# Time mix of an RWKV layer: carried sums moved by a maximum of a value with itself, and rows of x loaded one turn sooner

## What was changed

The two copies of 128x2 values between `ab` and `carry` become a maximum of the value with itself, which gives the same value from two sources. And `load(2)` is put ahead of the loop of the SyncE queue, so that the turn p of that loop asks for the rows of turn p+2 in place of p+1, ahead of its stores of z.

```diff
@@ sync, the SyncE queue
         for r in range(3):
             again(r)
+        load(2)
         for p in range(1, NS + 1):
-            if p + 1 < NS:
-                load(p + 1)
+            if p + 2 < NS:
+                load(p + 2)
             for r in range(4 * p - 4, 4 * p):
                 e.wait_ge(S.res.h, S.res.b + 2 * r + 2)
                 e.dma_start(out=z_rows[r], in_=M.xr[:, r % 3, :]).then_inc(zst[r % 3].up(16), 16)
@@ vector, wkv(q, dt)
-            v.tensor_copy(ab[:, :, 0:1], M.carry[:, dt, :].unsqueeze(2)).then_inc(S.rl.up(), 1)
+            last = M.carry[:, dt, :].unsqueeze(2)
+            v.tensor_max(ab[:, :, 0:1], last, last).then_inc(S.rl.up(), 1)
@@
             if q % 4 == 3:
                 v.memset(M.carry[:, dt, :], 0.0).then_inc(S.ob.up(), 1)
             else:
-                v.tensor_copy(M.carry[:, dt, :].unsqueeze(2), ab[:, :, 512:513]).then_inc(S.ob.up(), 1)
+                v.tensor_max(last, ab[:, :, 512:513], ab[:, :, 512:513]).then_inc(S.ob.up(), 1)
```

## The program it belongs to

```python
xn = layer_norm(_layernorm(x), ln1_w, ln1_b)
lx = time_shift(xn)
k = (xn * time_mix_k + lx * (1.0 - time_mix_k)) @ w_key
v = (xn * time_mix_v + lx * (1.0 - time_mix_v)) @ w_value
r = (xn * time_mix_r + lx * (1.0 - time_mix_r)) @ w_recept
# wkv: with a_t = e^-w a_(t-1) + e^k_t v_t  and  b_t = e^-w b_(t-1) + e^k_t,
#      out_t = (a_(t-1) + e^(u+k_t) v_t) / (b_(t-1) + e^(u+k_t))
out = wkv(exp(time_decay), time_first, k, v)
x = x + out * sigmoid(r) @ w_output
```

## The kernel as it stood

| | |
|---|---|
| median of the timed runs | 4907.13 us |
| profiled execution | 4899.35 us, span 4897.8 us |
| PE, DVE, ACT, POOL busy, whole span | 80%, 50%, 48%, 17% |
| time mix | about the first 790 us of the span |
| DVE busy in 40 slices of 122 us, the first seven | 5 8 8 8 8 8 4 |
| TensorE matmul busy in them | 3 7 7 6 7 7 6 |
| TensorE idle before V matmuls, for DVE `d1n` | 44.0 us in 23 waits, 100 to 790 us |
| DVE idle before the statistics, for rows of x | 43.4 us in 5 waits, 100 to 790 us |
| the memset of 128x2 in L296 | 60 ns each |
| fourth turn (memset in L296): first `d1n` to the end of the last scan | 339.34 to 379.01 us |
| fifth turn (copy in L298): the same | 427.57 to 468.43 us |

### Its profile

One profiled execution on the slowest core, in us unless ns is written; L12 is line 12 of the kernel. 1 busy time (PEld: TensorE's weight loads), 2 busy tenths in 40 slices (PEclk: granted clock), 3 DMA queues, 4 the chain that ended last, 5 costly groups with the idle time before them and its releaser, 6 DMA issues.

```text
span 4897.8 us, 63978 instructions; the slowest of 8 cores (4878.7 to 4897.8 us)
## 1 busy us (share of the span) xinstructions
PE 3935.3 (80%) x19456; PEld 1663.7 (34%) x19456; DVE 2424.9 (50%) x3917; ACT 2369.0 (48%) x3378; POOL 832.9 (17%) x638
## 2 busy tenths in 40 slices
PE   3776776999969995688869699975878999648886
PEld 1332332444434442233324333322333333213333
DVE  5888884556522332555533334453333444446653
ACT  3454443454520000444422599963328999434443
POOL 3545453000000223011100001130000111200111
PEclk9888997999989997788979699987888999769888
DMA  6111218622254657323220300016121000532222
GB/s 134 52 52 67 89 48 180 164 104 87 86 153 170 214 211 164 109 106 109 73 95 1 87 1 1 1 30 160 69 53 36 1 1 1 115 116 88 104 90 91
DMA packets 144442, 430.08 MB, mean 88 GB/s; under 512 B 18160, under 2 KB 18160, under 8 KB 144112
## 3 DMA queue, kind: packets, MB, share of 16 engines
q1 hardware_dynamic: 113008, 369.34, 21.6%
q0 software_dynamic: 31104, 56.64, 7.5%
HBM read 339.80 MB, written 125.83 MB: 95 GB/s over the span
## 4 chain that ended last, share of the span: by engine, by line
PE 61%; DVE 14%; issue 9%; DMA 7%; ACT 6%; SPq 2%; POOL 1%; DVEq 0%; ACTq 0%; POOLq 0%
PE FpK L889 9%; PE FpK L921 9%; PE L1DpoR L1644 4%; PE L0DpoR L1644 4%; PE L1Dpsc L1609 4%; PE L0Dpsc L1609 4%; PE L0pQ L1392 2%; PE L1pQ L1392 2%; PE FpR L904 2%; PE GpG L1199 2%; PE HpG L1199 2%; PE L1DpoD L1644 1%; PE L0DpoD L1644 1%; PE GpG L1222 1%; PE HpK L1211 1%
## 5 line engine op out<-in xcount | busy, mean ns | idle before, releaser
L1551 ACT ACTIVATE Lptb<-L0Dpsc 128x1024 bf16<-128x1024 f32 x544 | 506.5, 1078 | 71.3 <-PE L0Dpsc L1602 56.8
L1551 ACT ACTIVATE Lptb<-L1Dpsc 128x1024 bf16<-128x1024 f32 x544 | 506.4, 1079 | 68.9 <-PE L1Dpsc L1602 55.3
L921 PE MATMUL FpK<-Ffv,Factc 128*128 128x512 bf16 x2048 | 443.7, 380 | 37.1 <-DMA Factc<-actT 37.1
L889 PE MATMUL FpK<-Fmixk,Ffk 128*128 128x512 bf16 x2048 | 458.7, 387 | 1.8 <-DVE Fmixk L733 1.8
L1587 POOL TENSOR_TENSOR Losum<-Losum,Lodg 128x1024 bf16<-128x1024 bf16 x64 | 125.5, 1961 | 1043.0 <-DVE Lodg L1498 1043.0
L748 DVE TENSOR_TENSOR Factb<-Frelu 128x512 bf16<-128x512 f32 x256 | 174.9, 690 | 246.4 <-ACT Frelu L821 246.4
L921 PEld LDWEIGHTS FpK<-Ffv,Factc 128*128 128x128 bf16 x2048 | 200.7, 98 | 280.1 <-issue 39.6
L889 PEld LDWEIGHTS FpK<-Fmixk,Ffk 128*128 128x128 bf16 x2048 | 203.6, 100 | 252.6 <-issue 20.6
L821 ACT ACTIVATE Frelu<-FpK 128x512 f32<-128x512 f32 x256 | 152.1, 597 | 258.0 <-PE FpK L889 199.5
L1644 PE MATMUL L0DpoR<-Lptb,Lvres 128*65 128x512 bf16 x768 | 238.3, 392 | 0.3 <-ACT Lptb L1551 0.3
L1644 PE MATMUL L1DpoR<-Lptb,Lvres 128*65 128x512 bf16 x768 | 238.3, 392 | 0.3 <-ACT Lptb L1551 0.3
(11 more groups left out here) (258 smaller groups left out, 7114.4 us busy)
## 6 DMA issues: line engine op xcount, KB each, us to landing
actT<-Factb SPq DMA_DIRECT2D x64, 512.0 KB, 2.7
Factc<-actT SPq DMA_DIRECT2D x8, 4096.0 KB, 16.8
Axt<-x_in SPq DMA_DIRECT2D x32, 512.0 KB, 8.0
Axr<-x_in SPq DMA_DIRECT2D x32, 512.0 KB, 4.4
z_scr<-Axr SPq DMA_DIRECT2D x32, 512.0 KB, 3.2
Fxt<-z_scr SPq DMA_DIRECT2D x32, 512.0 KB, 6.7
Fzc<-z_scr SPq DMA_DIRECT2D x32, 512.0 KB, 6.0
Fxr<-x_in SPq DMA_DIRECT2D x32, 512.0 KB, 10.6
```

What stands on the lines that cost most here:

```text
L889: ins = t.matmul(pK[n % 4][:], M.fk[:, ct, ft * 128:ft * 128 + 128], M.mixk[:, ct, :], start=(ct == 0), stop=(ct == 7))
L921: ins = t.matmul(pK[n % 4][:], M.actc[:, pr, ft // 4, at:at + 128], M.fv[:, ft, nh * 512:nh * 512 + 512], start=(ft == 0), stop=(ft == 31))
L1551: a.activation(M.ptb[:, n % 3].rearrange("p a q -> p (a q)"), psc[n % 2][:].rearrange("p a q -> p (a q)"), AF.Exp).then_inc(S.pt.up(), 1)
```

## Forecast, written ahead of the run

The prediction took VectorE to set the pace of the time mix, the first 790 us or so, the only part that can change. 4907 less 32 us for the loads and 12 us for the copies gave 4863 us, between 4830 and 4890.

## Measured

Run time went down by 0.58%.

The changed kernel takes 4876.66 us (median) against 4907.13 us: ratio 0.9942, 95% interval 0.9922 to 0.9961. That is 0.6% faster, within the 2% to which the forecast gave 0.91. The profiled execution took 4875.7 us, with a span of 4874.1 us. The forecast was 4863 us in a range of 4830 to 4890.

The account below looks back on a forecast made before the run.

Parts of the forecast that it names:

- The load's gain: Time mix, turn's end: x rows land before VectorE needs them; gain 6 to 7 us a turn, limited by first V sum.
- 32 forecast: Time mix: earlier x loads save 6 to 7 us in each of some five turns, 32 us of 43 us waiting.
- The 12 us for the moves: Carried-sum copies on VectorE, 87 us busy, mostly waiting for GpSimd: replacing them gives about 1.5 us in eight turns, 12 us.
- price a maximum like a memset: Carried-sum copies on VectorE: a memset of the same 128x2 takes 0.06 us, so most of their 87 us is waiting.
- named only as a rival: Two-source moves also wait for GpSimd and x loads land late: all given back, near 4915 us; over 2% slower 0.01.
- the 1.5 us a turn: Recurrence: gain per turn from replacing copies, after the fourth turn, one copy already a memset, took 39.7 us, the fifth 40.9.
- the wait moves on to the scans: Recurrence: waiting for GpSimd comes back elsewhere; in the fourth turn the scan takes 2.37 us in place of 1.28.
- The strongest chance on the far side: Recurrence tiles: a scan ahead of GpSimd's product gives about 4.2 us a tile, some 4800 us; faster by over 2%: 0.08.

## Afterwards

### Why the prediction was right in its direction and its limits, and where it missed

**The main cause of the outcome.** The kernel became 30.5 us faster because the rows of x for the statistics are loaded before the turn's z rows are stored. Before, VectorE stood 43.4 us in five turns until they landed. With the earlier loads alone, and the carried sums still moved by copies, the ratio to the kernel before was 0.9949 (0.9929 to 0.9968), two executions of 4877.15 and 4879.21 us against 4876.66 us for the whole change. With the two-source moves alone, and the loads where they were, it was 1.0007 (0.9996 to 1.0018).

**The load's gain is smaller than the wait: the limit right, the size in part by luck.** The forecast said that the next recurrence also needs TensorE's first V sum, so that a turn gives back 6 to 7 us, less than VectorE waits for the rows. The limit is what the trace shows: from the last z to the next d1n all turns now take 16.02 us, TensorE's 14.06 us for the 64 matmuls of r and the first k and v sums behind them setting it, and VectorE stands 5.16 us for that V sum.

```profile
468.89 14.06 PE L543 MATMUL ApR<-Amixr,Awr 128*128 128x512 bf16 x64
```

The five turns save 8.8, 8.5, 7.7, 6.0 and 5.6 us, 36.7 in all against 32 forecast (slowest core before against slowest core after). In the turn that was read, the wait for the rows was 11.04 us and the gain 6.0, since 5.16 us of waiting for V stayed. The other four waits were shorter, 6.1 to 9.2 us, and by the same rule would have given only 1 to 4 us each. They gave more because on this core the mixed r inputs ahead of the statistics had taken 9.95 to 11.59 us in those turns, so that the wait ahead of the statistics did not show how late the rows were. (After the change they take 5.38 us in most turns, and one turn with 9.95 us has the same 16.02 us from the last z to the next d1n.) Why the r mixes were longer no run isolates. On core 4, where they took 5.4 to 6.1 us, the five waits sum to 53.8 us and the gain to 28.8.

Of the 36.7 us 3.2 go back, since the recurrence then starts right behind TensorE and ScalarE and meets their gaps in its fourth tile (0.79 us of waiting for e^k in turn 5). Turn 8 begins 33.2 us sooner on these two cores and 29.5 us in the mean of the eight, near the 32 forecast. The mean of the eight spans is 24.4 us shorter; where the other 5 us went after the time mix stays open.

**The 12 us for the moves: missed.** The forecast saw that the moves' time is mostly waiting for GpSimd, and still gave them 12 us of their 87 us of busy time; they gave nothing. The step that failed was to price a maximum like a memset, at almost nothing. That a two-source operation also waits for GpSimd was named only as a rival, together with loads that land late, and they did not land late. A maximum of 128x2 values with itself, both sources in SBUF, took 1139 ns where the copy took 1146, because it waits for GpSimd as the copy does: in a tile of the fifth turn it ends at 431.15 us and GpSimd's denominator sum at 431.13, and the copy before the change ended at 453.82 with the sum at 453.80. The fourth turn of the kernel before, from which the 1.5 us a turn were read, has a memset there, which has no source, and so could not speak for a maximum. The reading itself was also high: the two turns differ by 40.9 - 39.7 = 1.2 us, and of the eight turns two, the fourth and the eighth, have the memset already, so that the same rule gives 7 us and not 12. With GpSimd's denominator sum and product cut to 16 of their 512 columns the maximum fell to 175 ns with no change on VectorE. The Trainium skill, page "SBUF — State Buffer", section "Who interferes with whom", says that a VectorE instruction with two SBUF inputs contends with a GpSimd instruction that reads SBUF, and that one with at most one SBUF input outside the 2-port modes does not. By that rule the replacement keeps the wait; the trace agrees: 1139 ns for two sources, 148 ns for a one-source reduction that moves the same values, and d1n, with one of its two inputs in PSUM, takes 0.68 us while GpSimd's product runs.

**That the wait moves on to the scans: right.** When both moves were made with one source, a maximum over an axis of length 1, 62 us of busy time went from the moves, and the kernel took 4865.39 us, 11 us less than the changed one. The ratios to the kernel before, 0.9927 and 0.9942, have overlapping intervals; the recurrence of a turn, 39.7 against 41.3 us, shows the gain. The second scan took 1786 ns in place of 1255. So the forecast's 12 us is close to what a move that really doesn't wait is worth, but it was put down to one that does, and with 1.2 us misread as 1.5 and eight turns in place of six the agreement is luck.

What bounds a tile in which GpSimd's product runs is a sum of operations that exclude each other in turn: 1.7 to 1.9 us from the start of the numerator on VectorE to the end of GpSimd's denominator sum, which stands behind it, then 1.2 us for GpSimd's product and 2.4 us for the two scans. That is 5.3 to 5.5 us with 0.1 us before the next numerator left out, and such tiles take 5.4 to 5.6. With GpSimd's two operations cut to 16 columns nearly every tile fell to 4.1 us, and four cores were read with some 70 us less. On one of these, 48 us came off the recurrences and 25 us off the mixes between them.

**The strongest chance on the far side, a scan that gets in ahead of the product: half true.** The forecast gave this case tiles of 4.2 us and some 4800 us. With the one-source move the first scan does start ahead of the product, but the product then comes in between the two scans and the second one waits, so the last tiles of a turn still take 5.04 to 5.21 us. Tiles into which no product falls do take 4.1 us, and more than half of what they save is lost again in one tile, 7.83 us in place of 5.87, where VectorE waits 3.49 us for e^k from ScalarE (fifth turn).

### What to carry to other kernels

Before making a small VectorE operation cheaper, see whose work its length ends with: 1.1 us for 128x2 values, ending as GpSimd's operation ends, is a wait that the maximum with its two SBUF sources inherited here, and that a scan behind it inherited when the small one was freed. Ask what the engines' exclusive operations of one tile add up to; if that is the tile, look at moving or shortening one of them first. In a queue kept in program order, put a load whose buffer is free ahead of stores that wait for late results, and count as gain only the distance to the next limit, which here was TensorE's first V sum.

### What the runs showed of the hardware that was not expected

GpSimd and VectorE took turns where each had an operation waiting, in the tiles that were read: with one-source moves the order was denominator sum, first scan, product (2.17 us, 0.9 of it waiting), second scan (2.21 us, 1.0 of it waiting). The second scan did not follow the first although nothing else stood between them on VectorE.
